# Feed-forward's extremes: one absolute maximum over four chunks in place of a running maximum and minimum over two

### What does this kernel compute?

```python
def act_quant(x):
    scale = 127.0 / jnp.clip(jnp.max(jnp.abs(x), axis=-1, keepdims=True), 1e-05)
    return jnp.clip(jnp.round(x * scale), -128, 127) / scale
...
h = bit_linear(x, w1)                 # 1024 -> 4096, activations and weights quantised
h = depthwise_conv1d(h.transpose(0, 2, 1), conv_w, conv_b)   # 3 taps along the tokens
h = jax.nn.silu(h.transpose(0, 2, 1))
return bit_linear(h, w2)              # 4096 -> 1024; act_quant(h) needs max |h| of each token
```

### What does the change do?

The two running buffers `mxb` and `mnb` of two chunks each become one buffer of four places. A VectorE reduction reads four chunks of `h2` with the chunk as its innermost axis (a stride of 512 bf16 elements) and writes the maximum of the absolute values, 512 elements, into one place. Joins take the maximum of two places at a time where places have to be reused, and the fold at the end is one operation in place of three. The slots at which this is done change with it.

```diff
-        self.mxb = sb("c_mxb", [128, 2, 512], BF16)
-        self.mnb = sb("c_mnb", [128, 2, 512], BF16)
+        self.mxb = sb("c_mxb", [128, 4, 512], BF16)
...
-EXT_AT = {}
-for _g in range(15):
-    _slot = max(_i for _i in EDGE_AT if 4 * (_g // 2) in EDGE_AT[_i])
-    EXT_AT.setdefault(max(2 * _g + 3, _slot + 1, 12 + 2 * (_g // 2) if _g < 4 else 0), []).append(_g)
+EXTREMES = [("reduce", 0, 4, 0), ("reduce", 4, 4, 1), ("reduce", 8, 4, 2), ("reduce", 12, 4, 3),
+            ("join", 0, 2, 2), ("reduce", 16, 4, 2), ("reduce", 20, 4, 3), ("join", 0, 2, 2),
+            ("reduce", 24, 4, 2), ("reduce", 28, 2, 3), ("join", 0, 2, 2), ("join", 0, 1, 1),
+            ("reduce", 30, 2, 2)]
+EXT_FIRST = {12: [0], 14: [1], 16: [2], 18: [3], 20: [4], 21: [5], 25: [6], 27: [7], 29: [8],
+             31: [9, 10, 11]}
+EXT_LATER = {5: [0], 9: [1], 13: [2], 17: [3], 19: [4], 21: [5], 25: [6], 27: [7], 29: [8],
+             31: [9, 10, 11]}
...
-    def extremes(k, g):
-        src = m.h2[k % 2][:, 2 * g:2 * g + 2, :]
-        E.wait_ge(s.c_silu, 32 * k + 2 * g + 2)
-        E.wait_ge(s.c_edge, 8 * k + g // 2 + 1)
-        if g == 0:
-            E.tensor_copy(m.mxb[:], src)._wait_ge(s.c_maxT, k)
-            E.tensor_copy(m.mnb[:], src).then_inc(s.c_ext, 1)
+    def extremes(k, e):
+        kind, first, count, place = EXTREMES[e]
+        if kind == "reduce":
+            E.wait_ge(s.c_silu, 32 * k + first + count)
+            E.wait_ge(s.c_edge, 8 * k + (first + count + 3) // 4)
+            if e == 1:
+                E.wait_ge(s.c_maxT, k)
+            E.reduce_max(m.mxb[:, place, :],
+                         m.h2[k % 2][:, first:first + count, :].rearrange("p c t -> p t c"),
+                         axis=AX.X, apply_absolute_value=True).then_inc(s.c_ext, 1)
         else:
-            E.tensor_tensor(m.mxb[:], m.mxb[:], src, ALU.max)._wait_ge(s.c_ext, 16 * k + g)
-            E.tensor_tensor(m.mnb[:], m.mnb[:], src, ALU.min).then_inc(s.c_ext, 1)
+            E.tensor_tensor(m.mxb[:, 0:count, :], m.mxb[:, 0:count, :],
+                            m.mxb[:, place:place + count, :], ALU.max)._wait_ge(
+                s.c_ext, 13 * k + e).then_inc(s.c_ext, 1)
 
     def fold(k):
-        E.tensor_tensor(m.mxb[:, 0, :], m.mxb[:, 0, :], m.mxb[:, 1, :], ALU.max)._wait_ge(
-            s.c_ext, 16 * k + 16)
-        E.tensor_tensor(m.mnb[:, 0, :], m.mnb[:, 0, :], m.mnb[:, 1, :], ALU.min).then_inc(*own.step())
-        E.scalar_tensor_tensor(m.mxb[:, 1, :], m.mnb[:, 0, :], -1.0, m.mxb[:, 0, :], ALU.mult,
-                               ALU.max)._wait_ge(*own.last()).then_inc(s.c_fold, 1)
+        E.tensor_tensor(m.mxb[:, 1, :], m.mxb[:, 0, :], m.mxb[:, 2, :], ALU.max)._wait_ge(
+            s.c_ext, 13 * k + 13).then_inc(s.c_fold, 1)
...
-        if 0 < k < NW and i % 2 == 1 and i >= 3:
-            extremes(k, i // 2 - 1)
-        if k == 0:
-            for g in EXT_AT.get(i, ()):
-                extremes(0, g)
+        if k < NW:
+            for e in (EXT_LATER if k else EXT_FIRST).get(i, ()):
+                extremes(k, e)
         if i == 0 and 1 <= k <= NW:
-            extremes(k - 1, 15)
+            extremes(k - 1, 12)
             fold(k - 1)
```

### Where does the old version spend its time?

The page is one execution under the profiler, slowest core; times in us unless marked ns, Lnnn a source line. Parts: engine busy times, 40 slices in busy tenths (PEclk is TensorE's granted clock), DMA queues, the critical chain, the costliest instruction groups (busy, mean ns, idle before and its releaser), DMA issues.

```text
span 2487.3 us, 37537 instructions; the slowest of 8 cores (2467.6 to 2487.3 us)
## 1 busy us (share of the span) xinstructions
PE 2068.2 (83%) x11460; PEld 993.3 (40%) x11460; DVE 1855.0 (75%) x3177; ACT 1610.3 (65%) x2462; POOL 1111.2 (45%) x1447
## 2 busy tenths in 40 slices
PE   1777747689999999999998599999994688888885
PEld 0333313234444444444443245555553243333332
DVE  2667668999999999999896658888875546665543
ACT  1676646756656565656795648788885376666664
POOL 4556651045646465556555621112101445555544
PEclk9899968989999999999999899999995899999997
DMA  6688865401111111100366555544465722222111
GB/s 222 200 302 284 276 224 196 144 9 60 51 69 55 48 60 43 68 35 35 136 219 212 203 87 130 107 111 110 79 145 126 163 85 78 88 96 87 68 43 76
DMA packets 155725, 300.51 MB, mean 121 GB/s; under 512 B 77534, under 2 KB 83678, under 8 KB 155532
## 3 DMA queue, kind: packets, MB, share of 16 engines
q1 hardware_dynamic: 142136, 269.78, 35.4%
q10 hardware_dynamic: 7412, 23.09, 2.5%
q0 software_dynamic: 5984, 5.24, 1.5%
HBM read 227.29 MB, written 75.50 MB: 122 GB/s over the span
## 4 chain that ended last, share of the span: by engine, by line
PE 41%; DVE 27%; issue 8%; DMA 7%; ACT 7%; POOL 6%; ACTq 1%; SPq 1%; DVEq 0%; POOLq 0%
PE c_psH L1312 11%; PE c_psO L1346 9%; PE b_psP L1867 5%; DVE c_cv L1172 3%; PE f_psO L2272 3%; DMA a_wst<-c_w2t 2%; DVE c_mnb L1186 2%; PE f_psH L2291 2%; PE f_psQ L2304 2%; PE b_psP L1875 2%; DVE c_mxb L1185 1%; DVE c_w L489 1%; DVE c_cv L1174 1%; DMA x<-a_xs 1%; DVE b_sm L1516 1%
## 5 line engine op out<-in xcount | busy, mean ns | idle before, releaser
L1312 PE MATMUL c_psH<-c_xqT,c_w 128*128 128x512 bf16 x2048 | 496.7, 387 | 60.7 <-DVE c_cv L1174 59.6
L1312 PEld LDWEIGHTS c_psH<-c_xqT,c_w 128*128 128x128 fp8e4 x2048 | 197.5, 99 | 309.2 <-issue 97.0
L1074 ACT ACTIVATE c_cv<-c_psH,c_cw 128x512 f32<-128x512 f32 x256 | 175.2, 684 | 200.6 <-PE c_psH L1312 199.9
L1346 PE MATMUL c_psO<-c_w,c_h2b 128*128 128x512 fp8e4 x1024 | 243.2, 383 | 15.6 <-DVE c_h2b L1208 12.2
L1346 PE MATMUL c_psO<-c_w,c_h2a 128*128 128x512 fp8e4 x1024 | 244.2, 383 | 0.0
L2104 ACT ACTIVATE f_hs<-f_psH,f_b 128x512 bf16<-128x512 f32 x256 | 168.1, 684 | 114.9 <-PE f_psH L2291 114.8
L1755 ACT ACTIVATE b_pr<-b_psS,b_nb,b_scl 128x128 bf16<-128x128 f32 x512 | 192.8, 468 | 66.0 <-DVE b_nb L1806 65.4
L1867 PE MATMUL b_psP<-b_xqT,c_w 128*128 128x512 bf16 x1024 | 231.6, 379 | 3.0 <-DVE b_xqT L1652 1.8
L1172 DVE SCALAR_TENSOR_TENSOR c_cv<-c_psH,c_cw,c_cv 128x510 f32<-128x510 f32 x256 | 188.9, 738 | 50.6 <-ACT c_cv L1074 49.5
L1174 DVE SCALAR_TENSOR_TENSOR c_cv<-c_psH,c_cw,c_cv 128x510 f32<-128x510 f32 x256 | 191.6, 748 | 9.1
L1091 ACT ACTIVATE c_ur<-c_uf,cmagic 128x512 f16<-128x512 f32 x256 | 179.5, 711 | 25.8 <-DVE c_h2b L1208 11.6
(11 more groups left out here) (301 smaller groups left out, 4457.4 us busy)
## 6 DMA issues: line engine op xcount, KB each, us to landing
c_xs<-x SPq DMA_DIRECT2D x52, 512.0 KB, 4.3
c_xr<-x SPq DMA_DIRECT2D x32, 512.0 KB, 3.5
c_h2b<-c_w2t SPq DMA_DIRECT2D x32, 512.0 KB, 4.0
x<-c_xr SPq DMA_DIRECT2D x32, 512.0 KB, 2.6
c_h2a<-x SPq DMA_DIRECT2D x8, 2048.0 KB, 10.5
b_ctx<-b_cx SPq DMA_DIRECT2D x32, 512.0 KB, 3.7
c_h2a<-b_ctx SPq DMA_DIRECT2D x32, 512.0 KB, 5.4
a_xs<-x SPq DMA_DIRECT2D x24, 512.0 KB, 6.6
```

Of the source, the lines that this page charges most:

```text
L1074: E.activation(m.cv[i % 4][:], m.psH[i % 2][:], AF.Identity, scale=m.cw[:, 1, i:i + 1])._wait_ge(s.c_up, g + 1).then_inc(s.c_mid, 1)
L1312: ins = E.matmul(h[:], m.w1[:, c, 128 * i:128 * (i + 1)], m.cxqT[k % 2][:, c, :], start=(c == 0), stop=(c == 7))
L1346: ins = E.matmul(o[:, 512 * half:512 * (half + 1)], m.h2[k % 2][:, c, 128 * t:128 * (t + 1)], m.w2[:, c, 512 * half:512 * (half + 1)], sta ...
```

### How fast was the old version?

| | |
|---|---|
| time, median of 3 | 2489.01 us (2488.43 to 2489.31) |
| profiled execution, its own time | 2488.82 us |
| its span, slowest core (core 4) | 2487.3 us (all cores 2467.6 to 2487.3) |
| busy over the span: TensorE, VectorE, ScalarE, GpSimd | 2068.2, 1855.0, 1610.3, 1111.2 us |
| `L1185` and `L1186`, the running maximum and minimum, all windows | 230.0 us busy, 240 operations |

### What was predicted before the run?

TensorE was taken to pace the middle of the feed-forward (idle 18.0 us), VectorE both ends. Gains of 4, 12, 3 and 1 us made 20 us off 2489: 2469 us, range 2457 to 2483.

### What happened to the run time?

Run time went up by 1.0%.

The kernel became slower: 2516.0 us (median of 8 runs) beside 2490.1 us of the kernel before on the same chip, a ratio of 1.0103 (95% interval 1.0089 to 1.0117), some 26 us.

A forecast was written before the change was run, and what follows sets the result against it.

The forecast's parts named there:

- 2.2 were forecast: VectorE's new reduction: about 2.2 us for four chunks, 1.2 us for two, from the old reduction of 1024 elements at 1203 ns.
- so I expect the strided read at full rate: VectorE's new reduction: its strided read costs no extra time, as the edge multiply's strided operand took 550 ns for 384 elements.
- the forecast's own 1.07 ns an element and 0.1 us: VectorE's reduction: cost per element and fixed part, taken from the old reduction of 1024 elements at 1203 ns.
- The strongest way to a slower end: Every window: a 512-element stride halves the read rate, 4.3 us a reduction, taps stall, end near 2500 us; slower overall 0.12.
- Window 0 was to gain nothing: Window 0, without GpSimd's multiplies: extremes cost about 20 us of VectorE, as much as the undisturbed pairs; gain nothing.
- Windows 1 to 7 were to gain 20 us: Start of window 1 about 4 us, windows 1 to 6 12 us, window 7 3 us, shorter end fold 1 us.
- two thirds: Windows 1 to 6: two thirds of TensorE's 18.0 us of idleness goes, 12 us.
- the idle 18.0 us of TensorE in the middle: Feed-forward, 532 to 1262 us: TensorE sets the pace, so VectorE work removed returns at most its idle 18.0 us.
- The reduction isn't stretched beside GpSimd: VectorE's reduction, having one input, keeps its time beside GpSimd's multiplies, where pair operations took 1.65 and 2.84 us.

The follow-up runs named there:

- reductions of 0.20 us: The changed kernel with the reductions and first joins over 8 of the 512 tokens, same slots; 2446.0 us, ratio 0.9803 to the kernel before.

### Why was the prediction wrong?

The forecast was 2469 us, faster than 2489; measured were 2516.0 us beside 2490.1, slower.

**The main cause.** A VectorE reduction that takes each result from four separate places runs at some six tenths of the rate: 3.70 us for 2048 bf16 elements, where 2.2 were forecast. That price is the whole slowdown. With the same operations in the same slots, but four neighbouring elements per result, a reduction took 2.27 us and the kernel 0.9952 of the time before (0.9926 to 0.9979), where the change took 1.0103. With three of the four chunks, as far apart as in the change, it took 1.74 us for its 1536 elements, the full rate, and the kernel 0.9914.

**The step that failed** was "so I expect the strided read at full rate". It rested on the multiply at the windows' edges, which reads an fp32 operand at a stride, 384 elements in 550 ns. That operand goes round three places, and three places 1024 B apart also run at the full rate in a reduction (1743 ns for 1536 elements). The fourth place is what costs, and no row on which the forecast rested had four. A smaller slip beside it: by the forecast's own 1.07 ns an element and 0.1 us, 2048 elements come to 2.3 us and not 2.2; with neighbouring elements 2.27 were measured.

**The strongest way to a slower end** had been named: a read at half the rate because of the 1024 B stride, 4.3 us, an end near 2500. The direction was right, the reason was not. Four places 16 bytes apart took as long (3.69 us) as four 1024 bytes apart (3.73 us). The end was 2516.0 us, above that figure although the reduction was shorter than supposed. The Trainium skill, in "SBUF — State Buffer", in the note on cachelines under "Door 1: The DMA port swizzle", says that SBUF has lines of 16 bytes, that accesses in a row to the same line run at full bandwidth, and that each access that crosses to a new line pays a penalty. By that rule two and three chunks 1024 B apart would pay as well; here they did not (1.21 and 1.74 us), so the measurement decides: the cost began with the fourth place.

**Window 0 was to gain nothing.** It is the first 512 tokens, with no rounding of an earlier window beside it. It lost 11.7 us (128.8 to 140.5, median of eight cores), since VectorE is busy there for most of the time (117.8 of 129.0 us before, on core 4) and the reductions are paid in full. At the price supposed for a reduction the forecast would have held: with reductions of 2.27 us the window took 129.5.

**Windows 1 to 7 were to gain 20 us** (4 at the start of window 1, 12 in the middle, 3 in window 7, 1 at the last fold). They lost 14.3 (827.3 to 841.6). VectorE's work there hardly changed (763.1 to 767.4 us on core 4), but it came in blocks of 3.7 us, and behind them stood the taps, the convolution's multiply-adds for which the next up product of TensorE waits. The longest such wait in the middle went from 1.2 to 2.6 us, their sum from 17.3 to 24.0.

**On core 4 about half of that loss is TensorE's clock**, which the forecast left out. The matmuls there took 6.9 us longer for the same number (793.4 to 800.3): five times in the middle windows, each time behind a wait of 2.4 to 2.6 us, the granted clock fell to the lower level, 1.2 GHz, where before it stayed at 1.00. The cores differ by it: these windows took 835.6 us on the core with one dip, 838.7 with two, 840.4 with three, 840.0 with four, and 842.8 to 843.3 on the four cores with five. With reductions of 2.27 us there were no dips in the middle windows on any core.

**The sizes were off too.** With the reduction at 2.27 us these windows gained 8.1 us, not 20: the waits for taps fell by half (17.3 to 8.5 us on core 4), not by two thirds, and the joins of two places took 1.17 us on average where the undisturbed operation takes 0.68. And the idle 18.0 us of TensorE in the middle were no bound on what cheap extremes return: with reductions of 0.20 us a middle window of core 4 took 113.4 us instead of 118.0, some 28 us over the same stretch.

**What held.** The reduction isn't stretched beside GpSimd: its four-chunk form took at most 3.79 us on any core, and with neighbouring elements at most 2.28, while an operation of the two-input pairs before took between 0.67 and 2.84 us on core 4. The Trainium skill, in "SBUF — State Buffer", under "SBUF: two separate sides", says that a VectorE operation with two SBUF inputs and a GpSimd operation that reads SBUF exclude each other on a shared port pair; the trace agrees, also from the other side, as GpSimd's multiply fell from a median of 1206 to 1163 ns once the pairs were gone. What the faster multiplies were worth no run shows by itself; GpSimd's waits for ScalarE before them grew meanwhile (38.1 to 56.7 us on core 4).

### What carries over to other kernels?

Cost an operation by its access pattern, not by its element count: look for a row that goes round as many separate places per result as the new one, because here three were free where four cost 1.6 times the time. Before folding a chain of short operations into one long one, ask what stands behind it in the engine's queue: with nearly equal work, blocks of 3.7 us made TensorE wait longer than scattered pairs, and behind the longer waits its clock fell. And where the tuned engine leads in only one part of a stage, price the parts apart; window 0 repaid every microsecond that the reduction was shortened by, the others about a third (22.4 of 70 us).

### What did the runs show of the hardware?

A bf16 reduction on VectorE costs about 1.04 ns an element and some 0.15 us fixed, as long as a result comes from one, two or three places: 1.21 us for 1024 elements from two, 1.74 for 1536 from three, 2.27 for 2048 from four neighbours. From four places it costs 3.61 to 3.75 us on average for 2048 elements, or 1.7 ns an element, at distances of 16, 64, 256, 512, 1020 and 1024 bytes alike. Why the fourth place costs is open. Five or more places, places less than 16 bytes apart other than neighbours, and other types were not tried. One old fp32 reduction, eight elements 64 bytes apart for each of 16 results, took 242 ns for its 128 elements, too fast for the slow rate (some 0.22 us for the elements beside the fixed part); why is open.

TensorE's granted clock fell from 1.00 to 0.50, the lower of its two levels (1.2 GHz), at matmuls that had waited 2.4 to 2.6 us for their input, up to five times a core between 550 and 1280 us; in the kernel before, whose waits in the middle were at most 1.2 us on core 4 and 2.2 us on core 2, it did not fall there. Waits as long passed without a dip as well (on core 3 all but one), so what decides is open.
